# Gates laid down twice, and gate-spreading matmuls issued in pairs over 64 rows each

**Profile.** One profiled execution on the slowest core, in us unless ns is written; L12 is line 12 of the kernel. 1 busy time (PEld: TensorE's weight loads), 2 busy tenths in 40 slices (PEclk: granted clock), 3 DMA queues, 4 the chain that ended last, 5 costly groups with the idle time before them and its releaser, 6 DMA issues.

```text
span 189.8 us, 3423 instructions
## 1 busy us (share of the span) xinstructions
PE 169.3 (89%) x1127; PEld 126.5 (67%) x1127; DVE 129.4 (68%) x328; ACT 112.7 (59%) x236; POOL 100.7 (53%) x102
## 2 busy tenths in 40 slices
PE   6359789999999999999999966969999789999992
PEld 3026368777767877687987734746788568888860
DVE  4680885297876979779779999797234996534531
ACT  2214456645657545887565635835979868766721
POOL 8440063122234162380997934875869375877820
PEclk9957978999999999999999999999999999999999
DMA  5755850002000100000000000000000000110011
GB/s 183 219 134 135 314 162 3 2 7 52 2 0 0 31 28 3 0 0 5 0 3 2 0 2 3 0 2 0 0 0 3 0 0 0 55 54 6 0 55 55
DMA packets 8400, 7.22 MB, mean 38 GB/s; under 512 B 832, under 2 KB 6976, under 8 KB 8384
## 3 DMA queue, kind: packets, MB, share of 16 engines
q1 hardware_dynamic: 8240, 6.43, 11.7%
q10 hardware_dynamic: 144, 0.59, 1.0%
HBM read 5.96 MB, written 1.05 MB: 37 GB/s over the span
## 4 chain that ended last, share of the span: by engine, by line
PE 58%; DVE 27%; ACT 7%; issue 5%; DMA 2%; DVEq 0%; ACTq 0%
PE pQK L813 10%; PE pE L795 3%; PE pE L799 3%; PE pH L763 3%; PE pQK L907 3%; DVE kmask L1275 3%; DMA x_sb<-x 2%; PE pH L767 2%; PE pH L844 2%; PE pH L847 2%; DVE C L1128 2%; DVE xhat L1298 2%; PE pH L842 2%; PE pH L952 2%; PE pH L954 2%
## 5 line engine op out<-in xcount | busy, mean ns | idle before, releaser
L404 POOL TENSOR_SCALAR_AFFINE_SELECT D<-D 128x1024 f32<-128x1024 f32 x16 | 17.7, 1108 | 50.4 <-ACT D L570 50.3
L1275 DVE TENSOR_TENSOR kmask<-pQK,kmask 128x512 f32<-128x512 f32 x32 | 21.9, 688 | 23.7 <-PE pQK L907 12.8
L813 PE MATMUL pQK<-qT,kmask 128*128 128x128 f32 x256 | 34.0, 288 | 0.5 <-DVE C L1128 0.3
L813 PEld LDWEIGHTS pQK<-qT,kmask 128*128 128x128 f32 x256 | 31.0, 198 | 4.6 <-issue 4.6
L1128 DVE TENSOR_TENSOR C<-pQK,D 128x1024 f32<-128x1024 f32 x16 | 19.4, 1214 | 10.5 <-PE pQK L813 10.5
L655 ACT ACTIVATE sel<-kmask 128x512 fp32r<-128x512 f32 x29 | 18.3, 632 | 6.6 <-DVE kmask L1275 5.6
L570 ACT ACTIVATE D<-pE 128x1024 f32<-128x1024 f32 x16 | 16.3, 1018 | 8.1 <-PE pE L799 8.1
L459 POOL TENSOR_TENSOR Mst<-kmask,sel 128x512 fp32r<-128x512 f32 x10 | 12.9, 1295 | 5.2 <-ACT sel L655 5.2
L645 ACT ACTIVATE kmask<-pE 128x512 f32<-128x512 f32 x24 | 14.2, 591 | 0.0
L459 POOL TENSOR_TENSOR sel<-kmask,sel 128x512 fp32r<-128x512 f32 x9 | 11.7, 1299 | 4.0 <-ACT sel L655 4.0
L907 PE MATMUL pQK<-gateT,esel 128*128 128x512 f32 x32 | 12.6, 394 | 1.0 <-DVE gateT L1264 1.0
(11 more groups left out here) (182 smaller groups left out, 408.3 us busy)
## 6 DMA issues: line engine op xcount, KB each, us to landing
x_sb<-x SPq DMA_DIRECT2D x4, 256.0 KB, 3.8
ctxT<-ctx_cols SPq DMA_DIRECT2D x4, 256.0 KB, 4.8
ctx_sb<-ctx_rows SPq DMA_DIRECT2D x4, 256.0 KB, 6.0
kmask<-ctx_cols SPq DMA_DIRECT2D x32, 32.0 KB, 1.9
out<-kmask SPq DMA_DIRECT2D x3, 256.0 KB, 2.3
cst<-consts ACTq DMA_DIRECT2D x1, 576.5 KB, 4.1
up_sb<-up_w SPq DMA_DIRECT2D x1, 576.0 KB, 6.7
down_sb<-down_w SPq DMA_DIRECT2D x1, 576.0 KB, 8.2
```

Of the source, the lines that this page charges most:

```text
L404: nc.gpsimd.affine_select(out=d, in_=d, pattern=[[0, UHEADS * TILES], [1, P]], compare_op=ALU.is_ge, fill=0.0, base=0, channel_multiplier= ...
L813: last = nc.tensor.matmul(pQK[:, j, k, :], kmask[:, i % 2, q * UHEADS + j, t:t + P], qT[:, i % 2, t:t + P], start=True, stop=True, skip_gr ...
L1275: nc.vector.tensor_tensor(gact[n % 4], spread_bank(n), act[n % 4], ALU.mult).then_inc(gact_ready, 1)
```

**Old kernel.**

| what | value |
|---|---|
| median of three runs | 193.21 us |
| span of the profiled execution | 189.8 us |
| PE busy / DVE busy / ACT busy / POOL busy | 169.3 / 129.4 / 112.7 / 100.7 us |
| PE, DVE, POOL busy in 116 to 128 us (12 us) | 8.61 / 10.60 / 9.81 us |
| PE, DVE, POOL busy in 128 to 144 us (16 us) | 16.00 / 6.61 / 11.56 us |
| PE, DVE, POOL busy in 144 to 157 us (13 us) | 10.90 / 11.08 / 8.67 us |
| PE, DVE, POOL busy in 157 to 183 us (26 us) | 26.00 / 12.85 / 19.27 us |
| spreading matmuls L907 in all / from 128 to 183 us | 32 / 26 |

**Reference program.**

```python
x = x + xattn(layernorm(x), ctx, ctx)     # 8 heads of 16, decayed scores, head norm
xt = layernorm(x).reshape(-1, 128)         # 2048 tokens
shared = gelu(xt @ shared_up.T) @ shared_down          # 2 experts of 64
probs = softmax(xt @ router_w.T)                       # 16 experts
gate = probs where it is among the top 4, else 0
up_r = einsum('th,reh->tre', xt, routed_up)            # 16 experts of 64
act = gelu(up_r) * gate[:, :, None]
x = x + shared + einsum('tre,rhe->th', act, routed_down)
```

**Modification.** The gates are written twice, to columns 0-15 and 64-79 of a wider, zeroed `gate`, so that after the transpose they stand in rows 0-15 and 64-79 of PSUM and of `gateT`; their low parts go to rows 32-47 and 96-111. `esel` gets ones in the matching rows of all four groups of 32. The spreading matmuls of chunks n and n + 1 are issued together in the slot of the even chunk, one contracting over rows 0-63 and the other over rows 64-127, into two PSUM banks. Both wait for the weighing of every chunk before n, and one semaphore increment stands for both.

```diff
@@ buffers
-        gate = sb("gate", [P, PTILES, EXPERTS])
+        gate = sb("gate", [P, PTILES, HALF + EXPERTS])
+        quads = sb("quads", [P, EXPERTS])
...
         def spread_bank(n):
-            return pQK[:, 2 * (n % 2):2 * (n % 2) + 2, :, :].rearrange("p h k s -> p (h k s)")
+            k = 2 * ((routed(n) - 1) % 2)
+            return pQK[:, k:k + 2, :, :].rearrange("p h k s -> p (h k s)")
@@ GpSimd, at the start
+            nc.gpsimd.memset(gate[:, :, :], 0.0)
@@ ScalarE, take_gateT
-                nc.scalar.activation(gateT[0:EXPERTS, j * PTOK:(j + 1) * PTOK], pS[0:EXPERTS, :], ACT.Copy
+                nc.scalar.activation(gateT[0:HALF + EXPERTS, j * PTOK:(j + 1) * PTOK], pS[0:HALF + EXPERTS, :], ACT.Copy
@@ TensorE, turn_gate
-                    last = nc.tensor.transpose(pS[0:EXPERTS, k * P:(k + 1) * P], gate[:, k, :], ident)
+                    last = nc.tensor.transpose(pS[0:HALF + EXPERTS, k * P:(k + 1) * P], gate[:, k, :], ident)
@@ TensorE, spread_gate(n)
                 pe.wait_ge(gateT_ready, g + 1)
-                if n < 2:
-                    pe.wait_ge(C_ready, UNITS)
-                else:
-                    pe.wait_ge(gact_ready, routed(n - 2))
-                nc.tensor.matmul(spread_bank(n), esel[:, 2 * c:2 * c + 2, :].rearrange("p e n -> p (e n)"),
-                                 gateT[:, g * PTOK:(g + 1) * PTOK], start=True, stop=True).then_inc(spread_in_psum, 1)
+                for m in (n, n + 1):
+                    if routed(m) <= 2:
+                        pe.wait_ge(C_ready, UNITS)
+                    else:
+                        pe.wait_ge(gact_ready, routed(m) - 2)
+                for m in (n, n + 1):
+                    c, rows = m % CHUNKS, slice(HALF * ((m - n) % 2), HALF * ((m - n) % 2) + HALF)
+                    last = nc.tensor.matmul(spread_bank(m), esel[rows, 2 * c:2 * c + 2, :].rearrange("p e n -> p (e n)"),
+                                            gateT[rows, g * PTOK:(g + 1) * PTOK], start=True, stop=True)
+                last.then_inc(spread_in_psum, 1)
@@ TensorE, slots of the feed-forward part
-                    if n % CHUNKS < CHUNKS - 1:
+                    if n % CHUNKS % 2 == 0 and n % CHUNKS < CHUNKS - 1:
                         spread_gate(n)
@@ VectorE, route_c
-                nc.vector.tensor_tensor(gate[:, :, :], prob[:, :, :], rrec[:, :].unsqueeze(2).to_broadcast(wide),
-                                        ALU.mult).then_inc(gate_ready, 1)
+                for a in (0, HALF):
+                    last = nc.vector.tensor_tensor(gate[:, :, a:a + EXPERTS], prob[:, :, :],
+                                                   rrec[:, :].unsqueeze(2).to_broadcast(wide), ALU.mult)
+                last.then_inc(gate_ready, 1)
@@ VectorE, low_gate
-                nc.vector.tensor_tensor(gateT[LO:LO + EXPERTS, cols], pS[0:EXPERTS, :],
-                                        gateT[0:EXPERTS, cols].bitcast(F32), ALU.subtract).then_inc(gateT_ready, 1)
+                for a in (0, HALF):
+                    last = nc.vector.tensor_tensor(gateT[a + LO:a + LO + EXPERTS, cols], pS[a:a + EXPERTS, :],
+                                                   gateT[a:a + EXPERTS, cols].bitcast(F32), ALU.subtract)
+                last.then_inc(gateT_ready, 1)
@@ VectorE, weigh_experts
-                dve.wait_ge(spread_in_psum, routed(n))
+                dve.wait_ge(spread_in_psum, (routed(n) + 1) // 2)
@@ VectorE, at the start
-            nc.vector.tensor_copy(esel[:, :, :], const("selcol").unsqueeze(2).to_broadcast([P, EXPERTS, HID]))
+            nc.vector.tensor_reduce(quads[:, :], ident.rearrange("p (a e) -> p e a", a=4)[:, 0:EXPERTS, :], AX.X, ALU.add
+                                    ).then_inc(quads_ready, 1)
+            dve.wait_ge(quads_ready, 1)
+            nc.vector.tensor_copy(esel[:, :, :], quads[:, :].unsqueeze(2).to_broadcast([P, EXPERTS, HID]))
```

More of the change, by code:

```diff
@@ L29 @@
 LO = 32
+HALF = 64
 EXPERTS, TOPK, HID = 16, 4, 64
@@ L202, in build @@
         dve_consts = sem("dve_consts")
+        quads_ready = sem("quads_ready")
         vx_zeroed = sem("vx_zeroed")
```

**Estimate beforehand.** TensorE's matmul order was taken to bound 128-144 and 157-183 us, VectorE and its releases 116-128 and 144-157. Terms: -2.4 + 2.5 + 0.4 + 0.3 + 0.3 = +1.1 us, partly hidden to about +0.5: 193.7 us, range 191.0 to 196.5.

**Outcome.** Change in run time: +2.7%.

| | kernel before | changed kernel |
|---|---|---|
| median time | 192.2 us (191.14 to 193.76, 4 runs) | 197.33 us (196.74 to 197.75, 4 runs) |
| ratio | | 1.0271, 95% interval 1.02 to 1.0342 |
| span of the profiled execution | 189.8 us | 194.7 us |

The changed kernel is slower, by 5.1 us in the medians; the interval just leaves open whether it is slower by more than 2%. The changed kernel was timed in a set of its own, where the kernel before had a median of 192.2 us; in the sets of the experiments it had 191.1, 191.8 and 191.0 us, so a difference of about 1 us between two sets says little.

The account below looks back on a forecast made before the run.

Parts of the forecast that it names:

- Step: the pair gains nothing on TensorE: Feed-forward part, full stretches of TensorE: about 10 pairs save 2.4 us by running side by side and lose 2.5 us entering and leaving that mode.
- the overlap: Spreading matmuls on TensorE: two 64-row matmuls side by side cost 0.24 instead of 0.48 us, 2.4 us less over 10 pairs.
- two changes of mode: TensorE around each pair: entering and leaving the 64-row mode at 0.09 to 0.16 us per switch, 2.5 us more over 10 pairs.
- Step: the second copies: VectorE, gates and low parts written twice: 0.4 us more for a low-part subtraction and 0.3 us for gate products on the path.
- the low part ahead of the first chunk: VectorE: a second low-part subtraction of 0.68 us per pair of sequences, some 0.4 us of it on the path.
- the gate products: VectorE: a second gate product of about 0.24 us each, 0.3 us in all on the path.
- Step: the pair's wait for the chunk just before: Pair waits for the preceding chunk's weighing: 0.43 us slack where TensorE is full; from 116-128 and 144-157 us, some 0.3 us more.
- Step: part of the sum is hidden: Whole kernel: of the summed +1.1 us a part is hidden, leaving about +0.5 us.

**Why the prediction was wrong.**

The prediction was 193.7 us, about half a microsecond above the 193.2 us then known of the kernel before, in a range of 191.0 to 196.5; measured were 197.33 us, 5.1 us above the kernel before (192.2). Its direction was right and its size was not.

**Main cause.** VectorE lays down the gates and their low parts twice on the path that releases TensorE. With the second copies taken out of the changed kernel it took 192.0 us (188.9 to 195.1) instead of 197.3, near the 191.1 us of the kernel before in the same set; with the second copies alone added to the kernel before it took 195.2 us instead of 191.8. The second cause is the change of mode in TensorE: with the pairs put back to full rows, copies kept, the kernel took 196.0 us. The timed runs put the copies first. What the traces fix of each is of one size: 1.8 us for the copies, 2.0 to 2.1 us for pairs and halves together.

The span grew by 4.9 us in the two traces. By the traces of the experiments:

| part | us | from |
|---|---|---|
| last score product to second turn of the gates | 1.9 | 19.34 in the changed kernel against 17.44 |
| second copies between second turn and end | 1.2 | 59.61 with the copies alone against 58.41 |
| pairwise issue between second turn and end | 0.5 | 60.07 with pairs and copies against 59.61 |
| halves instead of full rows, second turn to end | 1.6 | 61.65 in the changed kernel against 60.07 |
| attention part | -0.3 | 109.97 against 110.24 |

Of the first row the copies make at least 0.6 us: with the copies alone the first spread came 9.09 us after the last score product instead of 8.51, with pairs and copies over full rows, at full clock there, 9.08. The rest of this row isn't divided among causes by the experiments. The whole way to the second turn took 18.79 us in a second trace of the unchanged kernel, 17.71 with pairs and halves but no copies, 20.04 with the pairwise issue alone, 20.32 with the copies alone, and 19.39 with pairs and copies over full rows.

**Step: the pair gains nothing on TensorE.** The forecast took 0.24 us off for the overlap and put 0.25 us on for two changes of mode. The overlap is real: one 64-row matmul and two of them take the same 1.10 us between the same full neighbours. The changes of mode were mis-sized: 0.41 us per visit (1.10 less three distances of 0.23). So a pair costs 0.17 us more than two full matmuls (1.10 against 0.93), and the pairs cost about 1.6 us in all instead of nothing. The price had been taken from the column-split matmuls of the attention part, 0.09 to 0.16 us per switch, and didn't carry over to row halves of 512 columns. A visit showed 0.10 us more on the way in, 0.20 us more on the distance behind the pair, and 0.11 us more on the one after that. The Trainium skill, "TensorEngine Tiling (Array Packing)", section "Tiling Modes", says that changing the mode drains the engine, whereas changing the tile does not. The trace agrees: the second half follows for nothing and both sides of the pair pay.

**Step: the second copies.** The forecast had 0.4 us for the low part ahead of the first chunk and 0.3 us for the gate products. The first was near (0.6 measured). What failed is that the second low part was charged once. It comes once for every pair of sequences, and the later ones were put at nothing. With the copies alone in the kernel the way from the second to the third turn of the gates was 0.75 us longer and that to the fourth 0.41 us. In the first of these places TensorE waits for the second pair's low part, because it reads the PSUM bank into which the next transposes go: 0.56 us with the copies alone, 0.59 in the changed kernel. Before, the low part had ended 0.14 us ahead of TensorE, so a stretch in which TensorE was full, 128 to 144 us, had only that much room. In the second place the low part stands on VectorE right ahead of the router's chain, whose end TensorE waits for. The timed loss with the copies alone, 3.4 us in the medians and 2.1 us between the shorter runs, is larger than these 1.7 us. The rest fell between the first spread and the second turn, 11.2 us there against 8.9 and 9.4 in the two traces of the kernel before. How much of it the copies bring every time, and how much is half clock and blocking by GpSimd, the traces don't separate.

**Step: the pair's wait for the chunk just before.** Expected 0.3 us. From the second turn on the pairwise issue as a whole measured 0.5 us beside the copies; with it alone, this wait held TensorE once, for 0.4 us, and in the changed kernel once, for 0.3 us. The slack that was read for it held. The timed runs of the pairwise issue alone, 188.1 to 196.7 us with a median of 195.3, don't confirm the small price: what they lost stays open.

**Step: part of the sum is hidden.** The forecast cut +1.1 us to +0.5 us. No such discount showed between the parts: with pairs and halves but no copies the kernel lost 2.14 us from the second turn on, against 0.46 + 1.58 from the others. Only within the mode change was something hidden, 1.6 us seen where 13 pairs at 0.17 us would be 2.2.

**Not in the forecast: the clock.** The granted clock fell to half for almost seven microseconds from 113 us, after TensorE had been busy for half of the microsecond before. The first spread came 0.9 us later than in the kernel with pairs and copies over full rows, which was at full clock there (9.97 against 9.08); at the second turn of the gates the two were level, 19.34 against 19.39, so in the span this stretch isn't seen to cost anything. A second trace of the unchanged kernel shows the same stretch, with 0.88 us up to the first spread and 1.35 us up to the second turn; so it isn't the change that makes it. The first trace of the unchanged kernel had 3 us at half clock from 26.5 us instead, so its mean clock of 0.973 hardly differs from the 0.965 of the changed kernel.

**Open.** Two runs of the kernel before took 186.4 and 186.5 us, at the same mean clock (0.98) as one of 191.0 us; no trace of such a run was taken. In the same set one run of the pairwise issue alone took 188.1 us and one of pairs and halves without copies 188.9 us, and none of the 14 runs with second copies came below 192.5 us. Whether the copies shut such short runs out isn't shown: 21 other runs of the kernel before had none below 189.5 us.

**What to carry to other kernels.**

A single pair of matmuls over row halves doesn't pay between full ones: here each visit to the mode costs 0.41 us and saves one matmul of 0.23 us. Two or more pairs in one visit might pay, by an estimate from these two figures; none was run. Before duplicating a small operand for it, follow the engine that writes the copies: a 0.68 us operation of VectorE was on the path in three places, though VectorE was idle for a third of the span. And ask in a full stretch how close each wait is to holding: here a slack of 0.14 us was all there was. Price a new mode by the distances between starts on both sides of it, as the durations of the instructions (0.50 us against 0.39) show only a part.

**What the runs showed of the hardware.**

- Two 64-row matmuls of 512 columns into two PSUM banks cost the same as one, 0.43 us to the next start. The third distance, between two full matmuls behind them, is still 0.34 instead of 0.23 us.
- The two small gate products took 1.43 to 1.46 us in all three kernels with copies at the second pair, where a GpSimd subtraction of 1.26 to 1.29 us started within 0.06 us of the first of them; at the other pairs they take 0.36 us. With the copies alone the two products end at 130.49 us and the GpSimd instruction at 130.41. The Trainium skill, "SBUF — State Buffer", section "Summary: rules for kernel authors", says that when a VectorE instruction with two SBUF inputs and a GpSimd instruction that reads SBUF meet, the second to issue is blocked fully until the first is done; the trace agrees. The copies don't bring this block: in the kernel before, the same GpSimd instruction held another product of the router's chain, which took 1.19 us and ended 0.08 us behind it.
- Around the end of the attention part, a stretch at half clock of three to seven microseconds fell at 113 us in some executions and at 119 us in others of nearly the same program, or not at all. Two traces of one and the same program differ in it: one has it at 113 us, the other has three microseconds at 27 us.
